# The first tile table of each attention built elsewhere in the step, and three tile loads ahead of a row copy

## What was changed

`dve_choose` for part 0 moves from the start of VectorE's step 20 to a place within it: after `normed(0)` in the first attention, after `send_to(4)` in the second. `dve_table` moves from the start of step 21 into step 20: after `choose(2)` and after `normed(0)`. `table` on TensorE moves from the end of step 20 to after `logits` in the first attention and to after `banks(2, 1)` and `less(2)` in the second. The five `taken` instructions move from `dve_choose` to the end of `dve_table`. The table of the second attention now takes in 13 batches instead of 12 (`ROUTED`), since it is worked out after `send_to(1)` of step 20, and its first load waits for the scatters of batches 10 to 12. SyncE issues the first three tiles' loads in step 21, ahead of its row copy, where it issued them in step 22.

```diff
--- before.py
+++ after.py
@@ -50,6 +50,7 @@
 TABLE_AT = 20
 TAIL = 22
 EARLY = 14
+ROUTED = (TABLE_AT - 8, TABLE_AT - 7)
 LEVELS = B * T // TILE
 FAR = 1000.0
 assert EARLY <= (2 * T * (TABLE_AT - 8) - E * (TILE - 1) + TILE - 1) // TILE and LEVELS * E == P
@@ -623,7 +624,9 @@
                             dst = qst[at:at + rows, i3, 0:H, :].rearrange("p h t -> p (h t)")
                             nc.sync.dma_start(dst, query_rows(i3, L, n)).then_inc(s_(f"st_in{i3}"), 16)
                             at += rows
-                more(*((3, 5) if not li else (3,)))
+                if isinstance(s, int) and s == TABLE_AT + 1:
+                    tiles_done(SLOTS)
+                more(*((0, 5) if not li else (0,)))
                 if RTE in on_:
 
                     sp.wait_ge("t_ready", V[RTE], apart=True)
@@ -651,6 +654,12 @@
             def step(s, m, on_, more):
                 if on_ == [SEND[li]]:
                     return
+
+                def first_table():
+                    if isinstance(s, int) and s == TABLE_AT:
+                        pe.wait_ge("max_read", counts_of(li + 1)[0])
+                        table(pe, li, 0, pM[0])
+
                 b, sl, V = names(li, s, m)
                 if li == 0 and isinstance(s, int) and s == MAXIMA:
                     pe.wait_ge("ones_set", 2)
@@ -876,6 +885,7 @@
                     queries_keys()
                     weigh(LAST, 1, 0)
                     logits()
+                    first_table()
                     more(1, 1)
                     banks(1, 1)
                     values()
@@ -938,9 +949,6 @@
                     banks(3, 3)
                     weigh(EXPS, 1, 1)
                     ranks()
-                if isinstance(s, int) and s == TABLE_AT:
-                    pe.wait_ge("max_read", counts_of(li + 1)[0])
-                    table(pe, li, 0, pM[0])
             attention_steps(pe, li, step, tiles_done)
 
         def table(pe, li, part, bank):
@@ -1155,10 +1163,10 @@
                     if RTE in on_ and i == 3:
                         dve_bias(dve, TN, "t", V[RTE], sl[RTE])
 
-                if isinstance(s, int) and s == TABLE_AT:
-                    dve_choose(dve, li, 0)
-                if isinstance(s, int) and s == TABLE_AT + 1:
-                    dve_table(dve, li, 0, pM[0])
+                def first_table(make):
+                    if isinstance(s, int) and s == TABLE_AT:
+                        make(dve, li, 0)
+
                 if li == 0:
                     maxima(0, 0)
                     shift(0)
@@ -1169,6 +1177,7 @@
                     maxima(0, 1)
                     norms(1)
                     normed(0)
+                    first_table(dve_choose)
                     more(1, 1)
                     norms(2)
                     maxima(0, 2)
@@ -1178,6 +1187,7 @@
                     maxima(1, 1)
                     choose(1)
                     choose(2)
+                    first_table(dve_table)
                     more(1, 0)
                     choose(3)
                     maxima(1, 2)
@@ -1338,7 +1350,7 @@
 
 
 
-            n0 = B if part else TABLE_AT - 8
+            n0 = B if part else ROUTED[li]
             dve.wait_ge("rank_read", B * li + n0)
             if part:
                 nc.vector.tensor_copy(pad_row[:, :], run[:, :]).then_inc(s_("pad_known"), 1)
@@ -1366,17 +1378,10 @@
                 nc.vector.scalar_tensor_tensor(out=spare[:, 0:n], in0=past[:, 0:n], scalar=float(E * LEVELS + E),
                                                in1=past[:, 0:n], op0=ALU.is_ge, op1=ALU.mult)
                 link(dve, nc.vector.tensor_copy(run[:, :], first_row))
-            else:
-
-                nc.vector.tensor_scalar(taken[:, 0:1], place_of[:, :], 0.0, FAR, ALU.is_lt, ALU.mult)
-                link(dve, nc.vector.tensor_scalar(taken[:, 1:2], place_of[:, :], EARLY - FAR, FAR, ALU.is_lt, ALU.mult))
-                link(dve, nc.vector.tensor_tensor(taken[:, 2:3], place_of[:, :], taken[:, 0:1], ALU.add))
-                link(dve, nc.vector.tensor_scalar(taken[:, 3:4], taken[:, 2:3], float(EARLY), None, ALU.min))
-                link(dve, nc.vector.tensor_tensor(terms[:, 2 * E:2 * E + 1], taken[:, 1:2], taken[:, 3:4],
-                                                  ALU.subtract))
-
-        def dve_table(dve, li, part, bank):
-
+
+        def dve_table(dve, li, part):
+
+            bank = pX[1] if part else pM[0]
             dve.wait_ge("table_ps", 2 * li + part + 1)
             n = NJ - EARLY if part else EARLY
             if part:
@@ -1385,6 +1390,15 @@
             else:
                 nc.vector.tensor_copy(t_row_i[0][0:1, 0:n], bank[0:1, 0:n])
             nc.vector.tensor_copy(t_exp_i[part][0:1, 0:n], bank[0:1, NJ:NJ + n]).then_inc(s_("tiles_known"), 1)
+            if not part:
+
+                nc.vector.tensor_scalar(taken[:, 0:1], place_of[:, :], 0.0, FAR, ALU.is_lt, ALU.mult)
+                link(dve, nc.vector.tensor_scalar(taken[:, 1:2], place_of[:, :], EARLY - FAR, FAR, ALU.is_lt, ALU.mult))
+                link(dve, nc.vector.tensor_tensor(taken[:, 2:3], place_of[:, :], taken[:, 0:1], ALU.add))
+                link(dve, nc.vector.tensor_scalar(taken[:, 3:4], taken[:, 2:3], float(EARLY), None, ALU.min))
+                link(dve, nc.vector.tensor_tensor(terms[:, 2 * E:2 * E + 1], taken[:, 1:2], taken[:, 3:4],
+                                                  ALU.subtract))
+
 
         def turn(li, j, k):
 
@@ -1402,7 +1416,7 @@
                 part, n = (0, j) if j < EARLY else (1, j - EARLY)
                 if j == 0:
                     sp.wait_ge("tiles_known", 2 * li + 1)
-                    for b in range(TABLE_AT - 8 - RING, TABLE_AT - 8):
+                    for b in range(ROUTED[li] - RING, ROUTED[li]):
                         sp.wait_ge(f"scat{b % RING}", sent(b, b % RING, li))
                 elif n == 0:
                     sp.wait_ge("tiles_known", 2 * li + 2)
@@ -1647,7 +1661,7 @@
                 more()
                 dve_choose(dve, li, 1)
                 more()
-                dve_table(dve, li, 1, pX[1])
+                dve_table(dve, li, 1)
                 more.rest()
 
             def sums(g):
```

## The program it belongs to

```python
x = x + attn_a(layernorm(x))      # 8 heads, causal
x = x + ffn(layernorm(x))
x = x + attn_b(layernorm(x))      # 16 heads
x = x + ffn(layernorm(x))

def ffn(t):                        # 8 experts, the best 2 of each token
    top_v, top_i = top_k(t @ Wr.T + br, 2)
    w = softmax(top_v)
    o = sum over the 2 experts e: w_e * (relu(t @ W1[e].T + b1[e]) @ W2[e].T + b2[e])
    return layer_norm(t + o) * gamma + beta
```

## The kernel as it stood

| | us |
|---|---|
| median of 3 runs | 945.51 (942.33 to 946.16) |
| the profiled execution, its own time | 949.54 |
| its span, first to last instruction | 947.7 |
| TensorE busy | 791.4 (84%) |
| VectorE busy | 630.8 (67%) |
| ScalarE busy | 473.8 (50%) |
| GpSimd busy | 434.3 (46%) |
| mean granted TensorE clock | 0.923 of full speed |

### One profiled run, no edit

One profiled execution on the slowest core, in us unless ns is written; L12 is line 12 of the kernel. 1 busy time (PEld: TensorE's weight loads), 2 busy tenths in 40 slices (PEclk: granted clock), 3 DMA queues, 4 the chain that ended last, 5 costly groups with the idle time before them and its releaser, 6 DMA issues.

```text
span 947.7 us, 20829 instructions
## 1 busy us (share of the span) xinstructions
PE 791.4 (84%) x6270; PEld 565.3 (60%) x6270; DVE 630.8 (67%) x2348; ACT 473.8 (50%) x1130; POOL 434.3 (46%) x516
## 2 busy tenths in 40 slices
PE   3599989988898899934899998999998799999920
PEld 1356655655687799931455555555544488999920
DVE  3457777764466466644888997898895475666657
ACT  3356666654332233312377776776766432433424
POOL 3002444443466376541243664565322475666643
PEclk9999999996799999975699998999998899999965
DMA  7635554450567777723434534443420378777754
GB/s 198 142 88 122 133 125 121 121 120 28 159 203 222 210 228 240 224 78 105 129 109 132 142 104 123 122 131 108 132 88 27 119 213 251 236 225 240 223 161 123
DMA packets 111668, 142.28 MB, mean 150 GB/s; under 512 B 14912, under 2 KB 90560, under 8 KB 108992
## 3 DMA queue, kind: packets, MB, share of 16 engines
q1 hardware_dynamic: 102480, 122.19, 47.2%
q0 software_dynamic: 9088, 18.89, 5.9%
HBM read 102.89 MB, written 36.66 MB: 147 GB/s over the span
## 4 chain that ended last, share of the span: by engine, by line
PE 55%; DVE 18%; issue 7%; DMA 7%; SPq 5%; ACT 5%; POOL 2%; DVEq 0%; POOLq 0%; ACTq 0%
PE attn L1466 13%; PE attn L740 6%; PE score L1457 6%; PE max L1457 6%; DVE mx L989 6%; PE max L706 5%; PE score L682 4%; PE misc L776 3%; PE misc L748 3%; DMA qst<-scr 2%; PE misc L806 2%; ACT prob L459 2%; PE attn L1446 2%; DMA qst<-mparts 2%; DVE stats L350 1%
## 5 line engine op out<-in xcount | busy, mean ns | idle before, releaser
L989 DVE TENSOR_REDUCE mx<-max 128x2 f32<-128x512 f32 x352 | 237.6, 682 | 83.9 <-PE max L706 77.8
L459 ACT ACTIVATE prob<-score 128x512 f32<-128x512 f32 x352 | 206.1, 602 | 118.0 <-PE score L682 115.3
L1542 POOL DMA_INDIRECT ys<-yt,idw x156 | 150.3, 964 | 113.3 <-DVE yt L1517 85.0
L1289 POOL DMA_INDIRECT xs<-row,index x128 | 127.7, 998 | 149.6 <-ACT prob L459 132.9
L1466 PE MATMUL attn<-wsl,prob 128*128 128x128 f32 x1248 | 157.4, 279 | 2.8 <-DVE prob L1530 2.1
L706 PE MATMUL max<-kst,qst 72*128 72x256 bf16 (+2 forms) x768 | 141.8, 275 | 20.1 <-DVE mx L989 13.3
L1466 PEld LDWEIGHTS attn<-wsl,prob 128*128 128x128 f32 x1248 | 149.0, 195 | 5.7 <-DVE prob L1530 3.7
L682 PE MATMUL score<-qst,kst 74*128 74x256 bf16 (+2 forms) x768 | 138.4, 270 | 3.7 <-DMA qst<-mparts 1.7
L1482 ACT ACTIVATE prob<-score,wsl 128x256 f32<-128x256 f32 x78 | 36.9, 473 | 189.8 <-PE score L1457 189.6
L740 PE MATMUL attn<-prob,vaug 128*32 128x256 f32 (+1 forms) x1536 | 119.8, 385 | 1.0 <-ACT prob L459 0.6
L368 POOL TENSOR_TENSOR rstd<-rstd,halfm 128x2 f32<-128x2 f32 (+1 forms) x65 | 51.5, 793 | 144.6 <-DVE rstd L361 143.6
(11 more groups left out here) (147 smaller groups left out, 1159.2 us busy)
## 6 DMA issues: line engine op xcount, KB each, us to landing
wsl<-in_wall SPq DMA_DIRECT2D x78, 578.0 KB, 4.3
scr<-parts SPq DMA_DIRECT2D x32, 384.0 KB, 3.0
qst<-scr SPq DMA_DIRECT2D x64, 192.0 KB
xt<-xs SPq DMA_DIRECT2D x78, 132.0 KB
kst<-scr SPq DMA_DIRECT2D x16, 576.0 KB
row<-row SPq DMA_DIRECT2D x32, 128.0 KB, 3.9
yg<-ys SPq DMA_DIRECT2D x32, 128.0 KB, 2.9
kst<-scr SPq DMA_DIRECT2D x16, 192.0 KB
```

The source lines that it names most:

```text
L459: nc.scalar.activation(prob[:, g % 2, k, :], pS[(g * NB + k) % 2][:, :], ACT.Exp)\
L989: nc.vector.tensor_reduce(mx[:, sl[4], a:a + 2 * n - 1:2], pM[(g * NB + k) % 2][:, :].rearrange("p (h w) -> p h w", h=n), axis=AX.X, op=AL ...
L1289: nc.gpsimd.indirect_dma_start(out=xs, out_offset=bass.IndirectOffsetOnAxis(ap=index[:, slot, c, k:k + 1], axis=0), in_=row[:, slot, c, k, ...
L1542: nc.gpsimd.indirect_dma_start(out=ys, out_offset=bass.IndirectOffsetOnAxis(ap=idw[:, k, c, 0:1].bitcast(U32), axis=0), in_=yt[:, k, c, :] ...
```

## On the chip

Change in run time: -0.99%.

| | before | after |
|---|---|---|
| median, measured together | 947.14 (942.33 to 952.93, 13 runs) | 938.41 (931.89 to 941.5, 13 runs) |
| ratio to before | | 0.9901 [0.9877, 0.9924] |
| the profiled execution, its span | 949.54, 947.7 | 939.87, 938.1 |
| TensorE, VectorE busy | 791.4, 630.8 | 782.1, 631.3 |
| mean granted TensorE clock | 0.923 | 0.936 |

The ratio is 9.4 us less, and the interval 7.2 to 11.6. VectorE, which the change reorders, is as busy as before; TensorE is busy 9.3 us less for the same matmuls. So part of the gain is time that TensorE's own work took at the lower clock level. (The trace of the changed kernel lacks 26 of 6270 matmul records.

What follows compares the result with a forecast made beforehand. It took step 20's `mparts` behind VectorE's table instructions, and the second attention's late tile 0 weights, to stall TensorE. Terms 2.1 + 2.0 + 2.1 + 1.3 = 7.5 us off 945.5 gave 938.0 us, range 932.0 to 943.5.

Steps and rivals of the forecast that it cites:

- third rival: Second attention, tile 0: the earlier loads gain nothing and the stall for weights stays; 941.4 us, chance 0.15.
- What bounds step 20: Both attentions: `mparts` stands behind twelve table instructions on VectorE, 2.17 us, while TensorE idles; nobody needs the table then.
- Stall of the first attention, 2.1 us: First attention, step 20: moving the table lets `mparts` and the chain behind it start 2.1 us sooner, between 2.02 and 2.17.
- Stall of the second, 2.0 us: Second attention, step 20: `mparts` follows the transposition of the maxima, saving 2.0 us, bounds 1.28 and 2.17.
- The clock, 1.3 us, second attention: Second attention, 727.7 to 734.2: without the stalls the half-clock fall may not come; 1.3 us taken, at most 2.9.
- The clock in the first attention, counted as staying down: First attention, 225.5 to 239.5: half clock assumed to remain, gain 0; about 4 us if full clock came, up to 6.6.
- The rival "both falls back": Both attentions, step 20: the clock gives both falls back, 6.2 + 1.3 + 4 = 11.5 us; 934.0 us, chance 0.15.
- Weights of tile 0, 2.1 us: End of second attention: earlier loads shorten the first expert matmul's wait for weights by 2.1 us, bounds 0 and 2.3.
- Twelve instructions moved, cost 0: VectorE: the moved table instructions fit in waits of 4.53, 6.88 and 2.11 us; cost 0, at most 1.3 us per attention.
- Row copy behind the weights, cost 0: Step 21: the row copy goes after the third weight load, at worst 0.5 us late for GpSimd, hidden; cost 0.
- The loads sooner: Second attention: `xt` goes at some 742.0, not 745.81, so weights come 1.8 us earlier against their user, up to 2.3.
- The rival "slower": Second attention: half clock spreads from step 20 up to the experts; 947.5 us, up to 951, chance 0.05.

Runs made afterwards that it cites:

- tables_first: Kernel before with the tables moved in the first attention alone, loads at their old place: 942.52 us, ratio 0.9969 [0.9939, 0.9999].
- filled_wait: Kernel before, stalls kept, with useless matmuls (nine in the first attention, seven and five in the second) in TensorE's step 20 waits: 942.5 us, ratio 0.9959.
- loads_second: Changed kernel, but the first attention's loads stay behind the row copy as before: 933.16 us, ratio 0.9872 [0.9833, 0.9911].
- tables_only: Tables moved as in the change, SyncE's loads left after the row copy of step 21 as in the kernel before: 938.32 us, ratio 0.9931 [0.9908, 0.9953].
- loads_only: Kernel before with only SyncE's three loads put ahead of the row copy of step 21, tables unmoved: 946.9 us, ratio 1.0008 [0.9978, 1.0037].
- after_again: The changed kernel run once more, nothing altered: 935.33 us beside 943.91 for the kernel before, ratio 0.9904 [0.9871, 0.9936].

## Afterwards

### Why the prediction was right, step by step

It said 938.0 us, between 932.0 and 943.5, and faster; 938.41 came. That the two agree within 0.4 us is luck. The prediction took 7.5 us off the 945.5 us that three runs of the kernel before had given. Beside the changed kernel that kernel has 947.14, and the gain is 9.4 us (7.2 to 11.6), so a gain about 2 us too small met a start that was 1.6 us too low. The terms of the sum were off both ways too. The price of the third rival has a slip: the loads alone gaining nothing leaves 7.5 less 2.1, which is 940.1 us, and its 941.4 drops the clock's 1.3 us as well.

- **What bounds step 20** was read rightly: `mparts` behind the table in VectorE's queue. Nobody needed the table sooner, for moved it costs nothing.
- **Stall of the first attention, 2.1 us.** VectorE's side happened as said. TensorE's side did not always: from the DMA's issue to its matmul nothing came back in three profiles with this order (2.45 us, as before), and 1.2 to 1.6 us in four (3.66 to 4.00 us). The step that failed in these four is "the chain behind it starts from VectorE too and moves with it": the issue moved, the landing not always. `tables_first` measured 2.9 us with an interval from 0.1 to 5.8, so the time neither confirms nor refutes the term; what is said of it here rests on rows.
- **Stall of the second, 2.0 us.** Right: from the start of the transposition to `mparts` it is 0.31 us instead of 2.27, 1.96 less. The idle before the first bank is gone, and behind the DMA's issue all is as before (2.58 us). The 0.99 us at the DMA that are left are TensorE being there sooner.
- **The clock, 1.3 us, second attention.** The mechanism is right: `filled_wait` keeps VectorE's order and so the late `mparts`, holds the clock, and shortens the stretch as the change does. The size is not, and here a term of the sum was mis-sized. It is 1.7 us against the profile the prediction had (21.96 less 20.28) and 6.2 us against the other profile of the same kernel (26.54 less 20.32). I took one execution's fall for the kernel's. The Trainium skill ("TensorE: Matmul & The Clock Gate", section on the HAM clock gate) calls the low level the default that activity lifts. The fills agree, since useless matmuls hold the clock at 2.4 GHz; the long fall does not, since TensorE was busy 22.78 of its 26.54 us and the level stayed low for some 20.
- **The clock in the first attention, counted as staying down.** It does still fall in the changed kernel (0.84 and 0.83 over the stretch, 0.72 and 0.75 before), less than it did: 10.2 and 6.8 us of low level in step 20, where both profiles before had 13.7, and none in `loads_second`, whose stretch takes 39.05 us instead of 42.60 and 41.57. Useless matmuls in its waits bring 38.53 us at 0.96. To put this term at nothing was wrong: by the stretches it is worth 0.8 us in the profiled execution, whose stretch also holds the 1.5 us of the late DMA, and up to 3.6 in `loads_second`. The rival "both falls back" was right for the second attention, and for the first in part, more or less by execution.
- **Weights of tile 0, 2.1 us.** Right at tile 0, 2.45 us between `tables_only` and the change by the rows, of which 1.1 are left by the fourth tile; 2.6 by the ratios, with intervals that overlap. What I hadn't seen is that the term hangs on the others: alone (`loads_only`) it bought nothing that can be told, since a longer step 20 covers a part of the weights' time anyway.
- **Twelve instructions moved, cost 0.** VectorE's wait for the logits shrank from 4.53 to 4.39 us and from 6.88 to 3.83 (the 1.3 us of the seven instructions and the 1.7 us of the clock), and it was still idle there. In the first attention the shrinkage is not the 1.3 us foretold, for the whole wait moved with the late DMA; in `after_again`, where the DMA was in time, the wait is 2.47 us.
- **Row copy behind the weights, cost 0.** It lands late, by 0.41 us at most, where 0.5 was said.
- **The loads sooner.** Against the copy of tile 0, `xt` now goes 5.7 us ahead (740.13 less 734.44), before 3.4 us (749.22 less 745.81). That is 2.3 us, against 1.8 to 2.3 in the term; in absolute time it is 11.4 us sooner, since all else moved too.
- **The rival "slower"** named a thing that exists, half clock for some 20 us through steps 20 and 21, but in the wrong kernel: it happens in executions of the kernel before and is what the change removes.

### What to carry to other kernels

An instruction chain that nobody waits for does not belong ahead of a small one that two engines and a DMA wait for; read which wait of the stage ends last, and put it in that engine's longest wait. A short stall of TensorE may cost more than its own length through the granted clock behind it (in the second attention 6.7 us, 3.7 to 9.8, for 2.0 of stall), and the cost differs between executions: profile a kernel twice before you price a fall, and test it by filling the wait with useless matmuls, which separates clock from stall in one run. A load moved sooner is worth at most what its user would otherwise wait, so price it again after each other stall has gone.

### What the runs showed of the hardware

- The same code after the same stalls (1.54 and 1.28 us against 1.53 and 1.28) had the low clock level for some 7 us or for some 20 in two profiles of the kernel before. TensorE was busy 22.78 of 26.54 us in the long one, and the level stayed low all the same. What decides between the two, and how often each comes, stays open: of five profiles with the stalls in the second attention and no filler, three had the long fall.
- Useless matmuls in waits pay. Together they are worth 7 us to the changed kernel (0.9829 against 0.9904), though TensorE is the engine that the page calls busiest. Which of the fills carries how much was not tried apart.
- The DMA of `mparts` (issued some 0.3 us behind the start of the tile's first instruction) made TensorE wait in the first attention 2.19 and 0.69 us in two profiles of the changed kernel, and 2.02, 1.89, 0.69 and 0.69 in four others whose code up to there is the same on every engine that takes part. From issue to matmul that is 3.66 to 3.95 us or 2.45. Its landing is not a constant of the kernel; what else is on the queues then was not separated. With the first table at its old place it was 2.44 or 2.45 us in all six profiles.
- A small copy issued behind the third tile's weights on the same queue took 4.99 us to be seen by its user, where 2.3 us was a landing before. The cost was hidden here.
- The same stretch of the first expert layer takes 35.8 to 38.3 us in the fourteen profiles, with the early loads (36.4, 35.8, 38.0) as without them (38.2, 37.6, 35.9). Two profiled executions can so differ by 2 us where nothing was changed.
